# Exponentials of a state-space scan's history moved from PSUM to SBUF, and a quarter of their weighting to GpSimd

**Trace summary.** One profiled execution on the slowest core, in us unless ns is written; L12 is line 12 of the kernel. 1 busy time (PEld: TensorE's weight loads), 2 busy tenths in 40 slices (PEclk: granted clock), 3 DMA queues, 4 the chain that ended last, 5 costly groups with the idle time before them and its releaser, 6 DMA issues.

```text
span 317.6 us, 4880 instructions; the slowest of 8 cores (312.0 to 317.6 us)
## 1 busy us (share of the span) xinstructions
PE 276.7 (87%) x1631; PEld 189.5 (60%) x1631; DVE 254.6 (80%) x306; ACT 197.4 (62%) x409; POOL 210.4 (66%) x208
## 2 busy tenths in 40 slices
PE   6689999879885989999898788679999889987994
PEld 3367755425643755656566455456565678976993
DVE  3696787969788689999998799996988889687532
ACT  4586667777987469787789776639515444353421
POOL 2498671588946909969699588745514697685750
PEclk9999999975979899999899689979999999999899
DMA  6963212799000000000000000004125324723101
GB/s 106 265 182 109 88 32 89 167 287 342 2 0 0 2 1 0 3 0 2 0 1 3 0 0 2 0 2 132 32 64 178 100 69 137 197 48 118 55 0 66
DMA packets 12321, 22.88 MB, mean 72 GB/s; under 512 B 2413, under 2 KB 3925, under 8 KB 12168
## 3 DMA queue, kind: packets, MB, share of 16 engines
q1 hardware_dynamic: 12296, 22.57, 24.8%
HBM read 21.60 MB, written 0.96 MB: 71 GB/s over the span
## 4 chain that ended last, share of the span: by engine, by line
PE 42%; DVE 20%; issue 13%; ACT 11%; DMA 7%; POOL 5%; SPq 1%; DVEq 0%; POOLq 0%; ACTq 0%
PE bank L742 11%; PE bank L705 6%; DVE bank L1297 5%; PE bank L51 4%; PE bank L53 4%; PE bank L52 4%; PE bank L752 4%; DMA q_late<-qw_d 4%; ACT bank L1036 4%; PE bank L719 3%; DVE prod L1307 2%; DMA gi<-g_idx 2%; DVE e_hist L1284 2%; DVE q_late L1401 2%; POOL a_diag L1478 1%
## 5 line engine op out<-in xcount | busy, mean ns | idle before, releaser
L1524 POOL TENSOR_TENSOR gain<-dtu_o,bb 128x1024 f32<-128x1024 f32 x32 | 75.2, 2358 | 4.1 <-DVE bank L1297 3.9
L1297 DVE TENSOR_TENSOR_SCAN bank<-bank,gain 128x1024 f32<-128x1024 f32 x32 | 73.2, 2288 | 2.6 <-ACT bank L1036 2.2
L742 PE MATMUL bank<-prod,ident 128*128 128x256 f32 x244 | 69.0, 431 | 2.0 <-DVE prod L1307 2.0
L742 PEld LDWEIGHTS bank<-prod,ident 128*128 128x128 f32 x244 | 50.5, 214 | 26.8 <-DVE prod L1307 9.5
L1036 ACT ACTIVATE bank<-dt,a_neg 128x255 f32<-128x255 f32 x128 | 53.0, 465 | 0.0
L1284 DVE TENSOR_TENSOR e_hist<-bank,dtu_t 128x1024 f32<-128x1024 f32 x32 | 38.8, 1213 | 15.2 <-ACT bank L1023 15.2
L1023 ACT ACTIVATE bank<-bank 128x1024 f32<-128x1024 f32 x32 | 32.3, 1010 | 21.8 <-PE bank L705 21.8
L705 PE MATMUL bank<-a_diag,tail_dt 32*128 32x512 f32 x128 | 37.4, 677 | 7.0 <-DVE e_hist L1284 7.0
L1307 DVE TENSOR_TENSOR prod<-bank,cc 128x1024 f32<-128x1024 f32 x32 | 38.8, 1213 | 0.6
L1579 POOL TENSOR_TENSOR wg_lo<-q,wg_hi 128x512 fp32r<-128x512 f32 (+1 forms) x14 | 16.7, 1200 | 15.9 <-ACT wg_hi L1143 15.8
L53 PE MATMUL bank<-xt_hi,wg_lo 128*128 128x256 f32 (+1 forms) x88 | 25.2, 287 | 0.0
(11 more groups left out here) (204 smaller groups left out, 590.5 us busy)
## 6 DMA issues: line engine op xcount, KB each, us to landing
wraw<-w_in SPq DMA_DIRECT2D x16, 256.0 KB, 3.9
q<-qw_gu SPq DMA_DIRECT2D x12, 256.0 KB, 4.4
bb<-bc_scratch SPq DMA_DIRECT2D x4, 512.0 KB, 8.4
cc<-bc_scratch SPq DMA_DIRECT2D x4, 512.0 KB, 12.7
wo<-w_out SPq DMA_DIRECT2D x1, 2048.0 KB, 18.8
q_late<-qw_gu SPq DMA_DIRECT2D x8, 256.0 KB, 3.5
q_late<-qw_d SPq DMA_DIRECT2D x6, 256.0 KB, 5.4
x_raw<-x SPq DMA_DIRECT2D x4, 256.0 KB, 6.9
```

The costliest lines, as they stand in the source:

```text
L742: last = pe.matmul(yp, ident[:, :], prod[:, s % RP, n, :], start=False, stop=(g4 == NG4 - 1 and n == count - 1))
L1297: dve.tensor_tensor_scan(state[s % 2], state[s % 2], gain[:, s % RG].rearrange("p n t -> p (n t)"), 0.0, ALU.mult, ALU.add).then_inc(h_don ...
L1524: pool.tensor_tensor(gain[:, s % RG], dtu_o[:, d % 2:d % 2 + 1, :].broadcast_to([P, 4, OWN]), bb[:, 4 * g4:4 * g4 + 4, :], ALU.mult).then_ ...
```

**Old kernel.**

| what | value |
|---|---|
| time, median of 3 runs | 319.02 us (318.49 to 320.63) |
| the profiled execution's own time | 319.37 us |
| its span on the slowest core | 317.6 us (cores 312.0 to 317.6) |
| TensorE matmul busy | 276.7 us, 87% |
| VectorE busy | 254.6 us, 80% |
| GpSimd busy | 210.4 us, 66% |
| ScalarE busy | 197.4 us, 62% |
| weighting, L1284, VectorE | 32 of 1213 ns, 38.8 us; 15.2 us idle before, for the exponential |
| exponential, L1023, ScalarE | 32 of 1010 ns, 32.3 us |
| gain, L1524, GpSimd | 32 of 2358 ns, 75.2 us |

**Task.**

```python
dt = softplus(ts @ W_dt.T + b_dt)                  # [b, L, 1024]
def step(state, inp):                              # state [b, 1024, 16]
    dt_t, B_t, C_t, u_t = inp
    dA = exp(dt_t[..., None] * A)                  # A = -exp(A_log)
    state = state * dA + (dt_t * u_t)[..., None] * B_t[:, None, :]
    return state, einsum('bdn,bn->bd', state, C_t)
y = scan(step) + x * D
x = x + (y * silu(gate)) @ W_out.T
h = silu(xn @ W_gate) * (xn @ W_up)                # weights: scale * (4-bit - zero), [512, 2*1376], [1376, 512]
x = x + h @ W_down
```

**Modification.** Exponentials from the seventh unit on (`h` from 6) are written by ScalarE to `e_hist` in SBUF instead of back to PSUM, and multiplied with `dtu_t` in place. Units 13, 17, 21, 25 and 29 are multiplied by GpSimd, the others by VectorE. TensorE's arguments of a unit wait, from `h` = 7 on, for the exponential of the unit before instead of its weighting. The last tile's contraction and the turn of its carry go ahead of and behind one group sum in slot 26. `gate_y(0)` goes from behind the product of slot 5 to ahead of that slot's scan, and the sums of tile 3 and the weightings of units 3 and 4 change places with their neighbours. In the feed-forward stage the loads of a pair's offset rows are issued two weight loads later. One semaphore is folded into another.

```diff
+    POOLED_AT = {s: s + 6 for s in range(NG4 + 3, UNITS_H - 6, NG4)}
+    POOLED = tuple(POOLED_AT.values())
+    IN_SBUF = range(6, UNITS_H)
...
+        def by_vector(h):
+
+            return h - sum(1 for pooled in POOLED if pooled < h)
+
+        def weights_of(h):
+
+            d, j = divmod(h, 2 * HB)
+            tb, half = divmod(j, 2)
+            by_block = dtu_t[:, d % RT, tb, 2 * BLK * half:2 * BLK * (half + 1)].rearrange(
+                "p (r x) -> p r x", r=2).unsqueeze(2).broadcast_to([P, 2, NS, BLK])
+            return e_hist[h // 2 % RE][:, 2 * half:2 * half + 2], by_block
...
-                    p, late = divmod(i - (AHEAD - UP + 1), UP)
+                    p, late = divmod(i - (AHEAD - UP + 3), UP)
                     if late == 0 and 2 <= p < PAIRS:
                         sp.wait_ge(gu_done, 2 * (p - 1))
                         load_offsets(p)
...
+                    elif h - 1 in IN_SBUF:
+                        pe.wait_ge(exp_done, h)
                     else:
-                        pe.wait_ge(weighted_done, {3: 2, 4: 3, 5: 4}.get(h, h))
+                        pe.wait_ge(weighted_done, {3: 2, 4: 3, 5: 4}.get(h, by_vector(h)))
...
-                    pe.wait_ge(weighted_done, 2 * HB * d + 2 * (tb + 1))
+                    pe.wait_ge(weighted_done, by_vector(2 * HB * d + 2 * (tb + 1)))
+                    if 2 * HB * d + 1 in POOLED:
+                        pe.wait_ge(pool_weighted, POOLED.index(2 * HB * d + 1) + 1)
...
+                    if s == GROUPS - 6:
+                        contract(DT - 1, 0)
+                        contract(DT - 1, 1)
                     if 0 <= s - 1 < GROUPS:
                         sum_group(s - 1)
+                    if s == GROUPS - 6:
+                        turn_carry(DT - 1)
...
                 def exponentials(h):
 
                     act.wait_ge(args_done, h + 1)
-                    act.activation(args_of(h), args_of(h), ACT.Exp).then_inc(exp_done, 1)
+                    made = args_of(h)
+                    if h in IN_SBUF:
+                        act.wait_ge(contracted, (h // 2 - RE) // HB + 1)
+                        made = weights_of(h)[0]
+                    source = args_of(h).rearrange("p (r n x) -> p r n x", r=2, n=NS) if h in IN_SBUF else args_of(h)
+                    act.activation(made, source, ACT.Exp).then_inc(exp_done, 1)
...
-                    dve.tensor_tensor(e_hist[h // 2 % RE][:, 2 * half:2 * half + 2],
-                                      args_of(h).rearrange("p (r n x) -> p r n x", r=2, n=NS), by_block,
-                                      ALU.mult).then_inc(weighted_done, 1)
+                    product, by_block = weights_of(h)
+                    raised = product if h in IN_SBUF else args_of(h).rearrange("p (r n x) -> p r n x", r=2, n=NS)
+                    dve.tensor_tensor(product, raised, by_block, ALU.mult).then_inc(weighted_done, 1)
...
-                    if not late_gate:
+                    if not catching_up:
                         for h in mine[:1]:
-                            weighted(h)
+                            if h not in POOLED:
+                                weighted(h)
...
+                def weighted_by_pool(h):
+
+                    pool.wait_ge(exp_done, h + 1)
+                    pool.wait_ge(tdtu_done, h // (2 * HB) + 1)
+                    product, by_block = weights_of(h)
+                    pool.tensor_tensor(product, product, by_block, ALU.mult).then_inc(pool_weighted, 1)
...
+                    if s in POOLED_AT:
+                        weighted_by_pool(POOLED_AT[s])
```

More of the change, by code:

```diff
@@ L154, in build @@
     BT, PADDED = 1, 5
-    ZERO_ROWS, SCALE_HI, SCALE_LO, OFFSET, OFFSET_HI, OFFSET_LO = 1, 2, 3, 4, 5, 6
+    ZERO_ROWS, SCALE_HI, SCALE_LO, OFFSET, OFFSET_HI, OFFSET_LO, HOT_ROWS = 1, 2, 3, 4, 5, 6, 7
     SMALL = 5
@@ L310, in build @@
         dth_done = sem("dth_done")
+        pool_weighted = sem("pool_weighted")
         first_soft, first_step, less_made = sem("first_soft"), sem("first_step"), sem("less_made")
@@ L316, in build @@
         pid_done, pidf_done, shift_done = sem("pid_done"), sem("pidf_done"), sem("shift_done")
-        group_step, group_out, group_in, hot_done = (
-            sem(n) for n in ("group_step", "group_out", "group_in", "hot_done"))
+        group_step, group_out, group_in = (sem(n) for n in ("group_step", "group_out", "group_in"))
         nibble_done, rows_made, quant_out = sem("nibble_done"), sem("rows_made"), sem("quant_out")
@@ L503, in _ @@
                     load_w(j)
-                sp.wait_ge(hot_done, 1)
+                sp.wait_ge(rows_made, HOT_ROWS)
                 sp.dma_start(hot_d, hot_r[:, :].bitcast(F32)).then_inc(quant_out, 16)
@@ L749, in out_product @@
                         pe.wait_ge(wo_in, 16)
-                        pe.wait_ge(weighted_done, UNITS_H)
+                        pe.wait_ge(weighted_done, by_vector(UNITS_H))
                     for t in range(TM):
@@ L810, in _ @@
                     for d in at_slot(s, 2):
-                        if d:
+                        if 0 < d < DT - 1:
                             contract(d, 0)
                             contract(d, 1)
-                            if d == DT - 1:
-                                turn_carry(d)
                     for d in at_slot(s, LEAD_DT):
@@ L1015, in copy_turned @@
                     if d >= RT:
-                        act.wait_ge(weighted_done, 2 * HB * (d - RT + 1))
+                        act.wait_ge(weighted_done, by_vector(2 * HB * (d - RT + 1)))
+                        if 2 * HB * (d - RT) + 1 in POOLED:
+                            act.wait_ge(pool_weighted, POOLED.index(2 * HB * (d - RT) + 1) + 1)
                     act.activation(dtu_t[:, d % RT].rearrange("p b c -> p (b c)"), tp_dtu[d],
@@ L1097, in _ @@
                             copy_carry_t(d)
-                    if s < GROUPS - 1:
-                        decays(s + 1)
                     for d in at_slot(s, 1):
@@ L1102, in _ @@
                             copy_carry(d)
+                    if s == GROUPS - 6:
+                        copy_carry_t(DT - 1)
+                    if s < GROUPS - 1:
+                        decays(s + 1)
+                    if s == GROUPS - 6:
+                        copy_carry(DT - 1)
                     if s == CATCH_UP - 1:
@@ L1126, in _ @@
                             skip_diagonal(d)
-                            if d == DT - 1:
-                                copy_carry_t(d)
-                                copy_carry(d)
                     for d in at_slot(s, LEAD_DT):
@@ L1253, in _ @@
                 dve.tensor_scalar(hot_r[:, :], hot[:, :], pidf[0:NGD, 0:1], None,
-                                  ALU.is_equal).then_inc(hot_done, 1)
+                                  ALU.is_equal).then_inc(rows_made, 1)
                 dve.wait_ge(rinv_done, 1)
@@ L1274, in weighted @@
                 def weighted(h):
-                    d, j = divmod(h, 2 * HB)
-                    tb, half = divmod(j, 2)
                     dve.wait_ge(exp_done, h + 1)
-                    dve.wait_ge(tdtu_done, d + 1)
+                    dve.wait_ge(tdtu_done, h // (2 * HB) + 1)
                     if h // 2 >= RE:
                         dve.wait_ge(contracted, (h // 2 - RE) // HB + 1)
-                    by_block = dtu_t[:, d % RT, tb, 2 * BLK * half:2 * BLK * (half + 1)].rearrange(
-                        "p (r x) -> p r x", r=2).unsqueeze(2).broadcast_to([P, 2, NS, BLK])
-                    dve.tensor_tensor(e_hist[h // 2 % RE][:, 2 * half:2 * half + 2],
-                                      args_of(h).rearrange("p (r n x) -> p r n x", r=2, n=NS), by_block,
-                                      ALU.mult).then_inc(weighted_done, 1)
+                    product, by_block = weights_of(h)
+                    raised = product if h in IN_SBUF else args_of(h).rearrange("p (r n x) -> p r n x", r=2, n=NS)
+                    dve.tensor_tensor(product, raised, by_block, ALU.mult).then_inc(weighted_done, 1)
                 def gate_y(d):
@@ L1354, in _ @@
                 weighted(2)
+                weighted(3)
                 tail_sums(1)
-                weighted(3)
-                weighted(4)
                 for s in range(GROUPS):
-                    late_gate = s == CATCH_UP
-                    if s % NG4 == 1 and s >= NG4 and not late_gate:
+                    catching_up = s == CATCH_UP
+                    if s % NG4 == 1 and s >= NG4:
                         gate_y(s // NG4 - 1)
                     scan_group(s)
+                    if s == 0:
+                        weighted(4)
                     mine = UNITS_AT.get(s, ())
-                    if late_gate:
+                    if catching_up:
                         weighted(EARLY_EXP)
                     for d in at_slot(s, LEAD_TURN):
-                        if d >= 3:
+                        if d >= 3 and not catching_up:
```

(9 more changed lines are left out.)

**Forecast.** It took VectorE to lead the history stage, TensorE and GpSimd close behind. From 319.0 us it took 1 us for the history stage and 3 us for the last stage's offset loads: 315 us, range 308 to 325.

**Effect.** Change in run time: +1.7%.

The changed kernel took 325.25 us in the median against 319.82 us: 1.017 times the time before, with a 95% interval of 1.009 to 1.026. It is slower, by 1.7%. One of the four runs of each kernel fell into a slower state (338.90 and 341.50 us); this ratio and the later ones use the other runs alone.

A forecast was written before the change was run, and what follows sets the result against it.

The forecast's parts named there:

- who pays for a collision: History stage: whichever engine comes second loses some 0.8 us; half of three collisions a tile on each, GpSimd 19.6, VectorE 18.8 us.
- history stage: Stretch of about 100 to 211 us, one channel tile some 19.5 us; forecast to gain 1 us in all.
- The size of a collision: History stage: 0.46 us lost to 0.67 us of overlap in the trace, so some 0.8 us for a 1.20 us weighting.
- The other side: History stage: all three collisions a tile on GpSimd, 20.8 us a tile, kernel 324 us; slower by over 1%: 0.28.
- Which engine leads: History stage: VectorE leads, busy 18.81 of 19.50 us a tile, TensorE 17.76 and GpSimd 16.03 close behind.
- Relief of VectorE: History stage: five of 32 weightings, 6.0 us, leave VectorE; part of its 8.9 us of waiting for exponentials goes too.
- The offset loads: Last stage: issued two weight loads later, they no longer hold those loads that VectorE and TensorE wait for; -3 us.

**Why the prediction was wrong.**

The main cause of the slowdown is VectorE's weighting from two SBUF operands, which excludes GpSimd's work on SBUF and is excluded by it. The stretch from scan 7 to scan 25 of VectorE's 32 state scans (0 to 31; about 111 to 204 us in the kernel before) took 100.6 us with it and 92.5 us before; with VectorE reading the exponentials from PSUM again and the rest of the change kept, GpSimd's five products too, it took 88.9 us, and the kernel 312.1 instead of 325.3 us. With no weighting left on GpSimd the same step back to PSUM brought this stretch from 100.9 to 90.3 us, and the kernel from 325.0 to 313.4 us. Putting the exponentials back in PSUM also makes TensorE wait for the weightings again, as before; that earlier start of TensorE was not tried apart, but the lengthened instructions are VectorE's and GpSimd's own.

- **The step that failed: who pays for a collision.** The forecast let one engine pay 0.8 us a collision and shared three collisions a tile evenly, so GpSimd would need 19.6 us, the tile keep its length and the history stage gain 1 us. In fact both engines paid, and scans 7 to 25 lost 8.1 us. On the slowest core VectorE's weightings grew by 21 x 0.85 = 17.9 us. GpSimd's carry additions grew by 32 x 0.315 = 10.1 us, its gains by 32 x 0.133 = 4.3 us and, in five tiles, its 255-wide subtractions from 801 to 1311 ns, 2.6 us: 17.0 us, or 0.81 us for each of the 21 weightings (in all its busy time grew by 20.2 us beside its five products). The forecast had 0.4 us a weighting on each engine. The trace shows the way: a weighting that finds a gain of 2.35 us half done waits for its end and takes 2.26 us, and GpSimd's next instruction waits for the weighting and takes 1.06 instead of 0.20 us. An engine that is busy 21.0 of 22.1 us has no gap in which to lose that time.
- **The size of a collision: about right, in the mean.** In the trace before, a short VectorE scan of two SBUF operands cost a GpSimd product 0.46 us, which was scaled to 0.8 us for a weighting. Measured on VectorE: 2064 - 1213 = 851 ns for each of 21 on the slowest core, 554 ns on the core with the least. Single weightings there took from 1.20 to 4.76 us, by what they met, so the rate holds for the sum and not for one collision. That a weighting from PSUM costs a gain nothing was read rightly too. In the trace before, two gains beside such a weighting took 4.68 us together, 2.34 us each:

```profile
130.31 4.68 POOL L1524 TENSOR_TENSOR gain<-dtu_o,bb 128x1024 f32<-128x1024 f32 x2
...
133.81 1.21 DVE L1284 TENSOR_TENSOR e_hist<-bank,dtu_t 128x1024 f32<-128x1024 f32 x1
```

- **The other side came near, in part by luck.** If GpSimd pays for all three collisions it needs 16.03 + 2.36 + 2.4 = 20.8 us a tile; the trace shows 21.0. It was priced at 324 us, and 325.25 were measured; it was given too small a chance. But it had VectorE pay nothing, and a tile of 20.8 us; the two tiles read took 22.1 and 22.2. The 8 us that it adds for six tiles are what scans 7 to 25 lost, and the terms that it left out (scan 0 later by 2.4 us, scans 0 to 7 and 25 to 31 shorter by 1.2 and 2.7 us) cancel but for 1.5 us.
- **Which engine leads: read from busy time alone.** VectorE was the busiest before (18.81 of 19.50 us a tile), but between 120 and 170 us the chain of work that ended last ran almost half over TensorE and less than a fifth over VectorE. So taking five weightings, 6.0 us, off VectorE gave 1.4 us in scans 7 to 25 while VectorE reads PSUM (90.3 against 88.9), and nothing while it reads SBUF (100.9 against 100.6). That GpSimd would be the fullest engine after the change was right.
- **Relief of VectorE: there, and worth nothing.** Its waits for exponentials went from 15.2 to 4.4 us in the whole kernel, and the kernel was slower all the same.
- **The offset loads: right.** Foreseen -3 us; the feed-forward stage went from 74.1 to 71.8 us, and with these loads alone put back it took 74.2 us.
- **The other moves: not counted, and a gain.** Scans 25 to 31 took 22.4 to 23.0 us in the changed kernel and all its variants, instead of 25.3. With the moves alone, exponentials and weightings as before, the kernel took 313.4 us, 0.978 of the time before. One of these moves is ScalarE's copy of a tile's carry, now ahead of the next slot's decays: with the moves alone it ends 0.67 to 1.04 us behind the copy of the turned carry in the second to the seventh tile, where it ended 1.75 us behind it. Which of the moves gives how much was not tried apart, but for the offset loads.

The Trainium skill, page "SBUF — State Buffer", section "Who interferes with whom", states that a VectorE instruction with two SBUF inputs contends with a GpSimd instruction that reads SBUF, and that one with at most one SBUF input, outside the 2-port perf modes, does not. The traces agree: 1214 ns with one operand in PSUM, beside gains of 2367 ns, and 2064 ns with both in SBUF, beside gains of 2491 ns.

**What to carry to other kernels.**

Where VectorE and GpSimd run side by side, moving an operand of a VectorE product from PSUM to SBUF is not free, even if the product by itself takes the same time (here 1.20 us for the shortest from SBUF, 1.21 us in the mean from PSUM): price it as a stop of both engines, once each, and add it to the one with the least slack. Read which engine leads from the chain that ended last, and not from busy time. Look in the trace before for one overlap of such instructions; it gives the rate, for the mean and not for a single case. When several things are changed at once, run the harmless ones alone: here the moves alone gained 7 us, which the move to SBUF more than took back.

**What the runs showed of the hardware that was not expected.**

A VectorE weighting (the product of exponentials and gains) that waits is not always next. In the changed kernel one started 0.03 us after a GpSimd sum and was passed by two further GpSimd instructions, so that it took 4.76 us instead of 1.20; six of the eight cores show the same, with 4.75 or 4.76 us. The timeline there, VectorE and GpSimd:

```profile
188.75 1.25 POOL L374 TENSOR_TENSOR dt<-dt,expo 128x512 f32<-128x512 f32 x1
188.78 4.76 DVE L1312 TENSOR_TENSOR e_hist<-e_hist,dtu_t 128x1024 f32<-128x1024 f32 x1
189.97 0.19 POOL L1568 TENSOR_TENSOR gain<-gain,carry 128x4 f32<-128x4 f32 x1
190.12 2.34 POOL L1552 TENSOR_TENSOR gain<-dtu_o,bb 128x1024 f32<-128x1024 f32 x1
192.53 1.07 POOL L1568 TENSOR_TENSOR gain<-gain,carry 128x4 f32<-128x4 f32 x1
```

The wait ended only behind the gain, at 192.46; the weighting ended 1.08 us later, and the addition that came last waited for it (1.07 us). The Trainium skill, page "SBUF — State Buffer", section "Summary: rules for kernel authors", says that the engine that issues second blocks until the first is done; here it blocked longer than that. Why the two were let pass, and not the addition after them, stays open.

The first of the 32 state scans (scan 0) started 1.6 to 2.8 us later in the median core of the changed kernel and of all four variants, which share the moved instructions. TensorE's granted clock goes with it. Cores that spent 7 us or more at its lower level (0.50 of full speed, 1.2 GHz) between 50 us and scan 0 began that scan at 70.7 to 73.4 us; the three cores of the kernels with the moves that never fell to it began at 68.5, 69.2 and 69.4 us, and the seven cores of the kernel before with at most 0.3 us of it at 67.2 to 68.6 us. Whether the moves bring the lower clock, or the clock the delay, was not tried.
